# Sparse attention: a batch's chain laid over the pairs of three batches, VectorE's work cut into smaller pieces

**Trace summary.** How to read it: one execution, slowest core, us unless ns; L and a number is a source line. 1 busy time by engine, 2 the same in 40 slices (tenths; PEclk the granted TensorE clock), 3 DMA queues, 4 the chain that set the end, 5 groups by cost and what they waited for, 6 DMA issues and landing times. The chain is left out here.

```text
span 2970.3 us, 61118 instructions
## 1 busy us (share of the span) xinstructions
PE 2423.8 (82%) x22169; PEld 1362.7 (46%) x22176; DVE 2437.4 (82%) x5364; ACT 2169.0 (73%) x2732; POOL 637.7 (21%) x1514
## 2 busy tenths in 40 slices
PE   4878787799999768888888888888888888876997
PEld 2323232344444335555555555555555555543775
DVE  5788787766666579999999999999999999957334
ACT  4777776113333469999999999999999999964432
POOL 0000000002222233333333333333333333210000
PEclk9999898699999969999989999999999999987999
DMA  6000000113434489999999999999999999971001
GB/s 189 2 3 2 3 3 3 50 43 107 113 104 120 101 133 174 180 177 176 175 174 178 174 177 177 188 172 172 167 180 172 171 169 184 189 182 37 1 0 50
DMA packets 1114604, 354.17 MB, mean 119 GB/s; under 512 B 1074906, under 2 KB 1088970, under 8 KB 1114340
## 3 DMA queue, kind: packets, MB, share of 16 engines
q1 hardware_dynamic: 1114340, 350.69, 62.1%
HBM read 75.03 MB, written 39.90 MB: 39 GB/s over the span
## 5 line engine op out<-in xcount | busy, mean ns | idle before, releaser
L1267 DVE TENSOR_SCALAR_CACHE_REDUCE p_sc<-p_ps_s 128x1000 f32<-128x1000 f32 x1344 | 1515.9, 1194 | 50.7 <-PE p_ps_s L1169 43.5
L1244 ACT ACTIVATE p_e<-p_sc,p_bias,q_scales 128x3072 uint16<-128x3072 f32 x448 | 1291.0, 2882 | 81.3 <-POOL p_bias L1121 77.8
L1169 PE MATMUL p_ps_s<-p_kT,p_qs 96*128 96x500 bf16 x2688 | 857.5, 403 | 303.6 <-DVE p_sc L1267 284.5
L1197 PEld LDWEIGHTS p_ps_o<-p_vh,p_et 128*128 128x128 f16 (+1 forms) x10528 | 472.9, 98 | 350.1 <-issue 61.8
L1197 PE MATMUL p_ps_o<-p_vh,p_et 128*128 128x32 f16 (+1 forms) x10528 | 476.7, 178 | 10.1 <-DMA p_et<-p_e 5.4
L1169 PEld LDWEIGHTS p_ps_s<-p_kT,p_qs 96*128 96x128 bf16 x2688 | 164.8, 100 | 431.3 <-DVE p_sc L1267 380.6
L524 PE MATMUL p_ps_u<-p_pair,p_w 128*64 128x448 f32 x896 | 236.2, 612 | 63.8 <-DVE p_pair L345 62.3
L1180 PE MATMUL p_ps_t<-identb,p_e 128*128 128x128 bf16 x3360 | 285.4, 232 | 2.9 <-ACT p_et L1228 2.9
L818 POOL TENSOR_TENSOR p_kd<-p_kd,p_part 125x512 f32<-125x512 f32 x48 | 55.5, 1156 | 919.3 <-ACT p_part L870 919.3
L419 ACT ACTIVATE p_u<-p_ps_u,p_b 128x448 f32<-128x448 f32 x224 | 141.6, 633 | 119.2 <-PE p_ps_u L524 116.4
L345 DVE TENSOR_SCALAR p_pair<-p_hn,p_hb 128x112 f32<-128x112 f32 x1120 | 221.3, 272 | 0.0
(11 more groups left out here) (179 smaller groups left out, 2830.0 us busy)
## 6 DMA issues: line engine op xcount, KB each, us to landing
k_parts_T<-p_kTs SPq DMA_DIRECT2D x96, 187.5 KB, 5.8
p_kT<-k_parts_T SPq DMA_DIRECT2D x96, 187.5 KB, 3.2
p_ctxT<-in_ctxT SPq DMA_DIRECT2D x24, 500.0 KB, 4.1
v_rows<-p_vf SPq DMA_DIRECT2D x48, 250.0 KB
p_vf<-v_rows SPq DMA_DIRECT2D x48, 192.0 KB, 3.3
p_et<-p_e SPq DMA_TRANSPOSE x448, 5.3
p_qs<-q_ints_T SPq DMA_DIRECT2D x48, 112.0 KB, 2.6
p_xa<-in_x SPq DMA_DIRECT2D x4, 896.0 KB, 10.8
```

The costliest lines, as they stand in the source:

```text
L1169: ins = pe.matmul(ps_s[:, g % 2, b, 0:MW], qs[:, h % 2, t * P:(t + 1) * P], kT[:, h % 2, g * GW + b * MW:g * GW + (b + 1) * MW], start=Tru ...
L1197: ins = pe.matmul(ps_o[:, h % 2, t * HD:(t + 1) * HD], et[0:rows, par, j, :].bitcast(FP16), vh[0:rows, h % 2, j * HD:(j + 1) * HD], start= ...
L1244: act.activation(e[:, par, lo:hi], sc[:, par, lo:hi], ACT.Exp, bias=bias[:, par:par + 1], scale=sq[:].rearrange("p h t -> p (h t)")[:, ds( ...
L1267: dve.tensor_scalar(sc[:, par, g * GW:(g + 1) * GW].rearrange("p (b n) -> p b n", b=GB), ps_s[:, g % 2, :, 0:MW], 1.0, None, ALU.mult, ALU ...
```

**Old kernel.**

| | us |
|---|---|
| time, median of 3 (lowest, highest) | 2978.42 (2973.49, 2983.0) |
| time of the profiled execution | 2972.06 |
| its span | 2970.3 |
| matmuls with W2 (L524), first to last start | 38.5 to 510.7 |
| TensorE, VectorE, ScalarE busy over the whole span | 2423.8, 2437.4, 2169.0 |
| VectorE pairs (L345), 1120 | 221.3 |
| ScalarE pairs (L405), 672 | 207.0 |
| TensorE W2 (L524), 896 | 236.2 |

**Reference program.**

```python
xn = (x - mu) * jax.lax.rsqrt(var + LN_EPS) * gamma + beta
h = jnp.einsum('bsd,fd->bsf', xn, W1)                                # F = 128
pair = jax.nn.relu(h[:, :, None, :] - h[:, None, :, :] + b1)         # 112 x 112 x 128 for each batch
pair = jax.nn.relu(jnp.einsum('bijf,gf->bijg', pair, W2) + b2)       # to 64
sim = jnp.einsum('bijg,og->bijo', pair, W3)[..., 0] + b3[0]
sim = sim.at[:, diag, diag].set(0.0)
_, top_idx = jax.lax.top_k(sim, k_sparse)                            # 11 of 112
...
qkv = jnp.einsum('bsd,ed->bse', xn, Wqkv) + bqkv                     # 32 heads of 2
scores = jnp.einsum('bhid,bhjd->bhij', q, k) / math.sqrt(HEAD_DIM)
scores = scores + mask[:, None, :, :]
attn = jax.nn.softmax(scores, axis=-1)
ao = jnp.einsum('bhij,bhjd->bhid', attn, v)
out = jnp.einsum('bsk,dk->bsd', ao, Wout) + bout
return x + out
```

**Patch.** The scores of a batch are moved one batch later, so that the gather, the scores and the mix of a batch lie over different batches of pairs; the queries and the split keys and values get three buffers in place of two. The scores are cut in two steps (products and sums; maximum and subtraction). The projection's evacuation moves to the next batch. Two operations go from VectorE to ScalarE: the negated h and the copy of the transposed mask. The table of positions is new, the gather goes in three pieces, and the way back of the output also waits for the evacuation of a later batch's input. The semaphore of hb is merged into that of hn. The loop takes one more round without pairs.

```diff
--- before.py
+++ after.py
@@ -104,8 +104,8 @@
         xnT = sb("xnT", [P, DC, S])
         hb = sb("hb", [F1, 2, S])
         hn = sb("hn", [F1, 2, S])
-        qkv = sb("qkv", [S, 2, 3 * SK])
-        kvp = sb("kvp", [S, 2, 3, 2 * SK], BF16)
+        qkv = sb("qkv", [S, 3, 3 * SK])
+        kvp = sb("kvp", [S, 3, 3, 2 * SK], BF16)
         kvr = sb("kvr", [S, 2, 2 * SK])
         pair = sb("pair", [F1, RING, GI * S])
         u = sb("u", [P, RING, GI // 2 * S])
@@ -139,19 +139,20 @@
         s_in, s_x = sem("s_in"), [sem(f"s_x{q}") for q in range(XQ)]
         s_w3z, s_w3g, s_aoz, s_stat, s_sqrt = sem("s_w3z"), sem("s_w3g"), sem("s_aoz"), sem("s_stat"), sem("s_sqrt")
         s_pc, s_qkv, s_start = sem("s_pc"), sem("s_qkv"), sem("s_start")
-        s_xn, s_xT, s_xnT, s_h, s_hq, s_hb, s_hn, s_kvp = (sem(n) for n in ("s_xn", "s_xT", "s_xnT", "s_h", "s_hq", "s_hb", "s_hn", "s_kvp"))
+        s_xn, s_xT, s_xnT, s_h, s_hq, s_hn, s_kvp = (sem(n) for n in ("s_xn", "s_xT", "s_xnT", "s_h", "s_hq", "s_hn", "s_kvp"))
         s_pairv, s_paira, s_mm1, s_u, s_mm2 = (sem(n) for n in ("s_pairv", "s_paira", "s_mm1", "s_u", "s_mm2"))
         s_sims, s_sim, s_mask, s_mT, s_mTs, s_cum, s_oh = (sem(n) for n in ("s_sims", "s_sim", "s_mask", "s_mT", "s_mTs", "s_cum", "s_oh"))
         s_g, s_pk, s_sc, s_ex, s_den, s_pv, s_aos = (sem(n) for n in ("s_g", "s_pk", "s_sc", "s_ex", "s_den", "s_pv", "s_aos"))
+        s_dot = sem("s_dot")
         s_ao, s_aoT, s_aoTs = (sem(n) for n in ("s_ao", "s_aoT", "s_aoTs"))
 
         AHEAD = 2
 
 
-        TOPK, MASKT, HOTS, SCORE, MIX, SCALE, NORM, HN, PROJ = 4, 6, 7, 12, 1, 2, 0, 5, 13
-        T_X, T_H, T_QKV, T_MASK, T_COUNT, T_AO = 0, 3, (6, 7), 5, 6, 9
-        T_GATHER = ((8, 0, 2), (9, 2, 5), (10, 5, 8), (11, 8, TOP))
-        A_EX, A_AO, A_X, A_H = 13, 11, (1, 2), 4
+        NORM, PROJ, SCORE, TOPK, SOFT, HOTS, MIX, SCALE = 0, 1, 3, 4, 5, 9, 10, 12
+        T_X, T_H, T_QKV, T_MASK, T_COUNT, T_AO = 0, 3, (6, 7), 5, 6, 2
+        T_GATHER = ((9, 0, 4), (10, 4, 8), (11, 8, TOP))
+        A_AO, A_X, A_H, A_EX, A_MT = 3, 1, 4, 6, 5
         DV = 5
         loads = [
             (w1[:], a["W1T"].rearrange("(c p) f -> p c f", p=P)),
@@ -246,13 +247,9 @@
 
             post = Chain(dve, s_pc)
 
-            def negate(b, par):
-
-                dve.wait_ge(s_hb, b + 1)
-                dve.tensor_scalar(hn[:, par, :], ps_hq[:, 0:S], -1.0, None, ALU.mult).then_inc(s_hn, 1)
-
-            def project(b, par):
-
+            def project(b):
+
+                par = b % 3
                 dve.wait_ge(s_hq, b + 1)
                 dve.tensor_tensor(qkv[:, par, :], ps_hq[0:S, 256:256 + 3 * SK], bqkv[:], ALU.add).then_inc(s_qkv, 1)
                 dve.wait_ge(s_qkv, b + 1)
@@ -274,11 +271,6 @@
                 post.link(dve.match_replace(rest2[:], best[:, 8:16], rest[:], FLOOR))
                 dve.tensor_scalar(mask[:], rest2[:], FLOOR, None, ALU.is_equal).then_inc(s_mask, 1)
 
-            def mask_copy(b):
-
-                dve.wait_ge(s_mT, b + 1)
-                dve.tensor_copy(maskT[:], ps_mask).then_inc(s_mTs, 1)
-
             def onehots(b):
 
                 dve.wait_ge(s_cum, b + 1)
@@ -286,15 +278,20 @@
                 dve.tensor_tensor(onehot[:], rankT[:].unsqueeze(1).broadcast_to([S, TOP, S]), rank[:],
                                   ALU.is_equal).then_inc(s_oh, 1)
 
-            def scores(b, par):
-
+            def scores(b):
+
+                par = b % 3
                 dve.wait_ge(s_g, b + 1)
                 later(dve, s_ex, b)
                 dve.tensor_tensor(prodk[:], got_k, qkv[:, par, 0:SK].unsqueeze(1).broadcast_to([S, TOP, SK]),
                                   ALU.mult).then_inc(s_pk, 1)
                 dve.wait_ge(s_pk, b + 1)
                 pr = prodk[:].rearrange("s t (h e) -> s (t h) e", e=SD)
-                post.link(dve.tensor_tensor(sc[:].rearrange("s t h -> s (t h)"), pr[:, :, 0], pr[:, :, 1], ALU.add))
+                dve.tensor_tensor(sc[:].rearrange("s t h -> s (t h)"), pr[:, :, 0], pr[:, :, 1], ALU.add)                   .then_inc(s_dot, 1)
+
+            def stabilise(b):
+
+                dve.wait_ge(s_dot, b + 1)
                 post.link(dve.tensor_reduce(mx[:], sc[:].rearrange("s t h -> s h t"), X, ALU.max))
                 dve.tensor_tensor(sc[:], sc[:], mx[:].unsqueeze(1).broadcast_to([S, TOP, SH]),
                                   ALU.subtract).then_inc(s_sc, 1)
@@ -323,22 +320,27 @@
 
             def run(b, par):
                 steps = []
-                if b >= 2:
+                if b < B - 1:
+                    steps += [(NORM, lambda: normalise(b + 1))]
+                if 1 <= b < B:
+                    steps += [(PROJ, lambda: project(b))]
+                if 2 <= b <= B + 1:
+                    steps += [(SCORE, lambda: scores(b - 2))]
+                if 1 <= b <= B:
+                    steps += [(TOPK, lambda: topk(b - 1))]
+                if 2 <= b <= B + 1:
+                    steps += [(SOFT, lambda: stabilise(b - 2))]
+                if 1 <= b <= B:
+                    steps += [(HOTS, lambda: onehots(b - 1))]
+                if 2 <= b <= B + 1:
                     steps += [(MIX, lambda: mix(b - 2)), (SCALE, lambda: scale(b - 2))]
-                if 1 <= b <= B:
-                    steps += [(TOPK, lambda: topk(b - 1)), (MASKT, lambda: mask_copy(b - 1)),
-                              (HOTS, lambda: onehots(b - 1)), (SCORE, lambda: scores(b - 1, 1 - par))]
-                if b < B - 1:
-                    steps += [(NORM, lambda: normalise(b + 1)), (HN, lambda: negate(b + 1, 1 - par)),
-                              (PROJ, lambda: project(b + 1, 1 - par))]
                 if b >= B:
                     for _, step in steps:
                         step()
                 else:
                     def pairs(g):
                         if g == 0:
-                            dve.wait_ge(s_hn, b + 1)
-                            dve.wait_ge(s_hb, b + 1)
+                            dve.wait_ge(s_hn, 2 * (b + 1))
                         later(dve, s_mm1, NG * b + g - RING + 1)
                         for r in range(DV):
                             i = row(g, r)
@@ -348,9 +350,8 @@
                     schedule(steps, pairs)
 
             normalise(0)
-            negate(0, 0)
-            project(0, 0)
-            for b in range(B + 2):
+            project(0)
+            for b in range(B + 3):
                 run(b, b % 2)
 
         @block.scalar
@@ -359,15 +360,16 @@
             act.activation(tmp[:], var[:], ACT.Sqrt).then_inc(s_sqrt, 1)
             act.preload_act_table(ACT.Exp)
 
-            def evac_x(b, half):
+            def evac_x(b):
                 act.wait_ge(s_xT, b + 1)
-                for c in range(half * DC // 2, (half + 1) * DC // 2):
+                for c in range(DC):
                     act.activation(xnT[:, c, :], ps_xT[:, c, 0:S], ACT.Identity, bias=beta[:, c:c + 1],
                                    scale=gamma[:, c:c + 1]).then_inc(s_xnT, 1)
 
             def evac_h(b, par):
                 act.wait_ge(s_h, b + 1)
-                act.activation(hb[:, par, :], ps_hq[:, 0:S], ACT.Identity, bias=b1[:, 0:1]).then_inc(s_hb, 1)
+                act.activation(hn[:, par, :], ps_hq[:, 0:S], ACT.Copy, scale=-1.0).then_inc(s_hn, 1)
+                act.activation(hb[:, par, :], ps_hq[:, 0:S], ACT.Identity, bias=b1[:, 0:1]).then_inc(s_hn, 1)
 
             def evac_sim(b):
                 act.wait_ge(s_mm2, SETS * (b + 1))
@@ -384,15 +386,24 @@
                 act.wait_ge(s_aoT, b + 1)
                 act.activation(aoT[:, ds(b * S, S)], ps_ao[0:SK, :], ACT.Copy).then_inc(s_aoTs, 1)
 
+            def mask_copy(b):
+                act.wait_ge(s_mT, b + 1)
+                act.activation(maskT[:], ps_mask, ACT.Copy).then_inc(s_mTs, 1)
+
             def run(b, par):
                 steps = []
                 if 1 <= b <= B:
-                    steps += [(0, lambda: evac_sim(b - 1)), (A_EX, lambda: exps(b - 1))]
-                if b >= 2:
-                    steps += [(A_AO, lambda: evac_ao(b - 2))]
+                    steps += [(0, lambda: evac_sim(b - 1))]
                 if b < B - 1:
-                    steps += [(at, lambda half=half: evac_x(b + 1, half)) for half, at in enumerate(A_X)]
+                    steps += [(A_X, lambda: evac_x(b + 1))]
+                if b >= 3:
+                    steps += [(A_AO, lambda: evac_ao(b - 3))]
+                if b < B - 1:
                     steps += [(A_H, lambda: evac_h(b + 1, 1 - par))]
+                if 1 <= b <= B:
+                    steps += [(A_MT, lambda: mask_copy(b - 1))]
+                if 2 <= b <= B + 1:
+                    steps += [(A_EX, lambda: exps(b - 2))]
                 if b >= B:
                     for _, step in steps:
                         step()
@@ -408,8 +419,7 @@
 
                 def relus(g):
                     if g == 0:
-                        act.wait_ge(s_hn, b + 1)
```

(24 more changed lines are left out.)

**Effect.** The edit saved 1.5% of the run time.

| | before | after |
|---|---|---|
| time, median (lowest, highest), 4 runs each | 2980.71 (2973.49, 2984.51) | 2935.86 (2924.81, 2942.69) |
| span of the profiled execution | 2970.3 | 2923.0 |
| matmuls with W2, first start | 38.5 | 35.1 |
| evacuation of the similarities, first and last start | 65.5, 513.3 | 60.3, 462.5 |
| output projection of this attention, first matmul | 534.4 | 485.1 |

The ratio is 0.985, 95% interval 0.981 to 0.989: 45 us less, by the interval 34 to 56. In the two profiled executions, 47.3 us apart, the sparse attention from its first pair matmul to the output projection takes 450.0 us in place of 495.9, which is 45.9 of them. That first matmul starts 3.4 us earlier, and what follows takes 2437.9 us in place of 2435.9.

A forecast was written before the change was run, and what follows sets the result against it. Bound per batch: a chain through top-k, pairs, mix and gather, 7.3 + 2.0 + 6.0 + 4.2 + 8 = 27.5, taken as 27.8 us. Saving 2.0 times 15 = 30, less 2.5 tail, net 27: 2952 us, 2937 to 2970 (8 in 10).

The forecast's parts named there:

- VectorE's 3.6 us stand still for the gather goes: Sparse attention: with the scores out of the batch where the gather ends, VectorE's 3.6 us stall per batch disappears.
- The scores, the projection, the mix and the scaling come in one lump between pairs: Kernel before, VectorE: these four together delay pairs, so TensorE waits 62.3 us in all, about 3.9 a batch.
- A circle sets the new period: Sparse attention: 7.3 us to top-k, 2.0 for it, 6.0 pairs, 4.2 other VectorE work, about 8 TensorE: 27.5 a batch.
- The gather waits for the mix: Sparse attention, group 9: TensorE's gather must now wait for the mix, which VectorE issues after pair group 10.
- TensorE's floor is near 26: Sparse attention: TensorE's own work keeps a batch from going below about 26 us.
- The tail grows by 2.5 us: Last batch of the sparse attention: the previous batch's mix stands ahead of the gather, adding some 2.5 us.
- The strongest way to a slower end: Waits for mix and ScalarE's input evacuation stop TensorE over 3.9 us: 30.5 us a batch, 2991 us; slower 0.05.

**Why the prediction was right in its direction and short in its size.**

**What made the kernel faster.** The change took the time from 2980.71 to 2935.86 us. The sparse attention's period, one batch, fell from 29.86 to 26.81 us (in a second pair of traces from 29.66 to 26.89), 15 times, 42 to 46 us. Two things did it, in about equal parts. With the chain laid back over two batches, and the rest of the change kept, the mean period was 28.22 us, with VectorE standing still 4.2 us a batch for the gather ahead of the scores: the third batch, which takes the scores out of the batch of their gather, is worth 1.4 us a period. The rest, 1.4 to 1.6 us, came with the smaller pieces, the new order and the two operations moved to ScalarE; put back on VectorE, these two alone gave 27.28 in place of 26.98 us at full clock, and 27.31 in place of 26.81 in the mean. Where the granted clock is 1.00, the kernel before has periods of 28.5 to 28.9 us and the version with two batches 28.3, so most of this second part is time that the kernel before loses in periods of a lower clock. That is read from periods of one kernel at different clocks; no run changed the clock alone. Its periods below that, at 0.94 to 0.84, take 29.4 to 32.3 us. (A period is the time from one batch's evacuation of the similarities to the next.) Windows of two periods of the kernel before next to each other, in its first trace (start:end, length, busy us of the engines, granted clock, DMA):

```profile
155.69:184.18 28.49, 23.15 (x144) 8.39 (x144) 23.67 (x99) 22.55 (x66) 0.00 (x0) 1.00 0.01 3
184.18:216.11 31.93, 26.00 (x140) 9.50 (x136) 25.89 (x108) 22.86 (x66) 0.00 (x0) 0.84 0.01 3
```

And its TensorE by the timeline, where the clock falls in another period:

```profile
362.23 0.97 PE L524 MATMUL p_ps_u<-p_pair,p_w 128*64 128x448 f32 x4 [2.02 <-DVE p_pair L345]
363.94 1.71 PE L462 MATMUL p_ps_sim<-p_u,p_w3g 128*32 128x448 f32 x4 [0.73 <-ACT p_u L419]
365.58 1.76 PE L524 MATMUL p_ps_u<-p_pair,p_w 128*64 128x448 f32 x4
...
371.47 0.97 PE L524 MATMUL p_ps_u<-p_pair,p_w 128*64 128x448 f32 x4 [0.69 <-DVE p_pair L345]
```

It stands idle for 2.02 us until VectorE's lump of scores (2.7 us) and the pairs behind it are done, and from 363.94 on four third-layer matmuls take 1.71 us and four with W2 1.76, against 0.97 for the same four at 362.23. In the same trace the granted clock reads 0.50 from 363.6 to 369.6 us.

The Trainium skill, "TensorE: Matmul & The Clock Gate", section "A second HAM failure mode: psum-queue depth-cycling", says of another kernel that short idle times between groups of matmuls let the clock go back and forth between its two levels, and that throughput is lost. These traces agree: 1.76 and 0.97 us for the same four matmuls, and a mean clock over the middle 14 batches of 0.91 before and 0.97 after.

**Step by step.**

- "VectorE's 3.6 us stand still for the gather goes": it went, but 3.0 us of waiting for the similarities came in its place, so by itself it says little of the gain. With the chain over two batches VectorE stood still for 4.2 us a batch, longer than in the kernel before, and the period was 28.3 us, 1.4 to 1.6 less than there.
- "The scores, the projection, the mix and the scaling come in one lump between pairs": misread. In the kernel before five rows of pairs stand between each two of them (from 361.16, 363.80, 365.19 and 367.66 us); the lump is the scores alone, 2.7 us.
- "A circle sets the new period: similarities, top-k, six groups of pairs with the work between, mix, gather, rest of TensorE": right up to the pairs. With 1.3 us of VectorE's work moved ahead of the top-k, out of it, the period was 25.74 us at full clock, and with 1.4 us moved behind the top-k, into it, 28.46, from 26.98; estimated were 25.7 and 28.4. The means went by 0.6 and 2.2 us, as the clock changed with them.
- "The gather waits for the mix": the gather starts 0.14 us after the mix, but TensorE is busy until 0.01 us after it too, and of 14 batches one waited for the mix, 0.4 us. What it waits for is the pairs of group 6, and its own work from there on is as long as the way over the mix. With the negation ahead of these pairs (0.27 us) and the mask's copy behind them (0.21) back on VectorE, the period at full clock grew by 0.3 us, not by both, and only then the gather waited for the mix, 3.5 us in 13 batches.
- The size of that circle was the step that failed. I summed 27.5 us and took 27.8; it is 26.98. Its pieces were forecast as 7.3 us to the top-k, 2.0 for it, 10.2 to the end of the mix and 8 for the rest of TensorE. The trace has 6.9, 2.0, 9.4 and, with 0.1 of latency, 8.6. The stretch from the top-k to the end of the mix was estimated 0.8 too large and the way to the top-k 0.4, TensorE's end 0.6 too small, and 0.3 was added without a row for it. Against the mean periods this is 0.9 to 1.0 us, 14 to 15 us in all; the 2.0 us a period of the forecast were 2.8 to 3.0.
- "TensorE's floor is near 26": no row shows it. TensorE's busy time of 25.19 us, beside which it stood, is that of a period at a clock of 0.89; in the changed kernel at 1.00 it is 22.4, and the version with 1.3 us moved ahead of the top-k went below 26, to 25.74.
- "The tail grows by 2.5 us": from the last evacuation of the similarities to the output projection it went from 21.0 to 22.6 us, 1.6 more. With two batches it was 21.1, so the third batch costs it.
- The low clock was not a term of the sum. The prediction took 29.84 us at a clock of 0.89 as the price of the work, where periods at 1.00 took 28.5; that the new order would hide most of the difference was not seen.
- The strongest way to a slower end, TensorE stopped by the mix and by the output's way back, has a real wait in it: 2.24 us at the output's transposition. It ends 6.7 us before TensorE's next matmuls with the pairs of group 6, for which TensorE stands idle another 1.0 us at full clock, and so costs nothing there.

How far the time lies below 2952 us is partly luck of the runs: the same two kernels measured again differed by 29 us, not 45. The stage itself became 40 to 46 us shorter in both pairs of traces, so 27 was too little, whatever the luck.

**What stays open.** Which of the smaller pieces keeps TensorE's clock up was not taken apart, but for the two operations moved to ScalarE, which account for 0.5 us of the mean period; only the sum of the others was. That the low clock lengthens the periods of the kernel before, and is not only a sign of them, rests on the slower matmuls in them. Why a period falls to 0.94 in one batch and not in the next, with the same waits in both, no trace here shows.

**What to carry to other kernels.**

In a software pipeline of several engines, follow one item once around and write down which waits are in the circle; work moved out of it into a wait is free, and work moved in costs its full length (1.3 us out, 1.4 us in, both found again in the period at full clock), as long as no second way of the same length runs beside it. Compare periods at one granted clock before putting a time to a change: the same code took 28.5 and 31.9 us. And a wait may be hiding something: with TensorE's wait for pairs behind the top-k nearly gone, a low clock (0.94) that had cost nothing took 1.0 us a period.

**What was not expected of the hardware.**

TensorE's clock fell after single idle stretches of 2.0 to 2.2 us in some periods and not in others with the same idle stretch: the output's transposition waits 2.2 us in every batch of the changed kernel, and its periods read 1.00 or 0.94. At the low level four matmuls with W2 took 1.76 us in place of 0.97. The stages behind the change, the same code in all kernels, took from 2425.1 to 2448.1 us in eight traces, a spread of half of what the change gained. How much of it is scatter and how much comes with the kernel is not known: the kernel before, traced twice, took 2435.9 and 2433.7 there, the changed one 2437.9 and 2443.7.
